# First stage of a four-layer network: g's low-rank part and second products moved ahead of k, and the first load split off

## The chip, the cores and the metric

The kernel runs on the eight cores of one Trainium2 chip. Each core computes 256 of the 512 tokens of one of four batches; two cores share a batch, and the first stage, which is a recurrence over all 512 tokens, is computed by both of them in full. No core sends anything to another. The time is the device time of the slowest core in microseconds (us).

## The reference

Four layers follow each other: a time-mixing and channel-mixing block (RWKV), a cross-attention with an MLP, a grouped attention, and a gated cross-attention. Only the first part of the first layer, the time mixing, is touched. For a normalized input `xa` of 512 tokens by 512 channels:

```python
sx = concatenate([state, xa[:-1]]) - xa
xxx = xa + sx * maa_x
t = tanh(xxx @ maa_w1).reshape(L, 5, 32)             # low-rank part: 5 x 32 columns
m = einsum("lfd,fdc->lfc", t, maa_w2)                # second products, five mixtures
xw, xk, xv, xr, xg = (xa + sx * (maa_f + m_f) for f in "wkvrg")
w = exp(-exp(time_decay + tanh(xw @ decay_w1) @ decay_w2))
r, k, v, g = xr @ Wr.T, xk @ Wk.T, xv @ Wv.T, silu(xg @ Wg.T)
# per head (32 of 16 channels), over time:  out = r . (faaaa * k v^T + s);  s = k v^T + w * s
y = group_norm(out) * g @ Wo.T
```

All of it is float32.

## The kernel before, in words

Every stage is one block in which each engine runs its own list of instructions, written out by hand, and waits on semaphores. The first stage is `time_mix` (from line 165). Channels lie on partitions in four tiles of 128 (`CT`), the 512 tokens along the row. A float32 matmul shows in the trace as two passes of 512 columns.

*SP's queue* (lines 324 to 372) issues, in this order, x, the small constants, the ten loads of `mixing` (low-rank weights of all five mixtures in one load, then g's second weights, the decay's, the second weights of w, k, v and r), the five big weights of 1 MB each (Wk, Wv, Wr, Wg, Wo), and three small loads `keep` for which it waits. Then it copies v's three bfloat16 parts into `vstack`, twelve copies for each tile, each part as soon as ScalarE has it; after the decay's products it loads the first pieces of the next stage's key weights, and once g's last second product is made, the context into the space of the low-rank weights (`early_ctxT`).

*TensorE* (from 559): transposes x; waits for all ten mixing loads; makes the low-rank products t0 (v, w, k, r: 128 columns) and t1 (g: 32 columns), lines 573 to 579; waits until ScalarE has taken the tanh of both; makes the second products of v and w (`mixing_of`, line 590), 64 rows each, v and w at different halves of the array; v's projection (`project`, 603); the second products of k and r; the parts of v (`leave`, 623) between the decay's low-rank products (641); r's last second product; k's projection; the decay's second products (664); three spreads of v (`spread_v`, 675). In the loop over 64 steps come r's projection, g's four second products in steps 1 to 3 (32 rows each, all on the same 32 rows of the array), and from step 4 on (`FIRST_AT`) the projections of the next tile.

*VectorE* forms `sx` and `xxx` (799, 802), then for each second product one shift `(m + maa) * sx` (807), part of the additions of xa (821), and from there on the loop: for step n the product of a spread v with k (829) and a scan along time (839), `update(n + 1)` ahead of `scan(n)`; in steps 2 to 5 it shifts g as well. *GpSimd* does the other additions (377); in the loop, r times the scanned state (416), and behind steps 1 to 4 g's additions. *ScalarE* copies and applies functions. The PSUM banks go round in rings (`Ring`): `work` has four banks and a fixed order of items, in which an item waits until the one four places ahead is drained.

Of the kernel before, what the change touches and what calls it, by code (L numbers as in the profile page):

```python
# [23 lines left out]
P = 128  # L24
# [3 lines left out]
C = 512  # L28
CT = C // P
TT = T // P  # L30
QT = TQ // P
DMA = 16
# [131 lines left out]
def time_mix(nc, x_in, x_all, park, moments, ident, keep, w, constants, cm_w, keys):  # L164


    DM, DD = 32, 64
    NF = 5
    EPS = 1e-5
    NAMES = "wkvrg"  # L170
    W_, K_, V_, R_, G_ = range(NF)
    SHIFTS = [(f, ct) for f in (V_, W_, K_, R_) for ct in range(4)]
    BY_DVE = [(V_, 3), (W_, 2), (W_, 3), (K_, 2), (K_, 3)]
# [8 lines left out]
    with stack:  # L182
# [9 lines left out]
        maa_w2g = maa_w2g[0:DM, :]  # L192
        decay_w1 = decay_w1.rearrange("p (c h d) -> p c h d", c=CT, h=2)
# [23 lines left out]
        rk = [sb(f"rk{i}", [P, T]) for i in range(2)]  # L217
        tanhg = rk[1][0:DM, :]
        wT, kT, vT, rT = (sb(f"{n}T", [P, CT, T]) for n in "wkvr")
# [56 lines left out]
        mix = place.ring("mix", vspread_banks, mix_order)  # L276
        first_v = place.ring("first_v", [yacc_bank], [("v", 0)])

        def ring_of(item):
            return mix if item in mix_order else first_v if item == ("v", 0) else work  # L280

# [7 lines left out]
        ident_loaded, keep_loaded = sem("ident_loaded"), sem("keep_loaded")  # L289
        mix_loaded, ctx_loaded, wk_loaded = sem("mix_loaded"), sem("ctx_loaded"), [sem(f"wk_loaded{i}") for i in range(2)]  # L290
        w_loaded = {n: sem(f"loaded_{n}") for n in weights}
# [17 lines left out]
                 (head_mean[:], constants["head_mean"]), (centre[:], constants["centre"])]  # L309
        mixing = [(maa_w1, w["maa_w1"]), (maa_w2g, w["maa_w2"][4])]  # L310
        for half in range(2):
            mixing += [(decay_w1[:, :, half, :], w["decay_w1"]), (decay_w2[DD * half:DD * (half + 1), :], w["decay_w2"])]
        mixing += [(maa_w2[f][DM * f:DM * (f + 1), :], w["maa_w2"][f]) for f in range(4)]

# [8 lines left out]
        @block.sync  # L323
        def _(sp):
            for tt in range(TT):
                sp.dma_start(x_all[:, tt, :], x_in[tt * P:(tt + 1) * P, :]).then_inc(x_loaded[tt], DMA)
                if tt == 0:
                    sp.dma_start(ident[:], constants["ident"]).then_inc(ident_loaded, DMA)
            for dst, src in small:
                sp.dma_start(dst, src).then_inc(small_loaded, DMA)  # L330
            sp.wait_ge(padded, len(maa_w2))
            for dst, src in mixing:
                sp.dma_start(dst, src).then_inc(mix_loaded, DMA)
            for n in ("Wk", "Wv", "Wr", "Wg", "Wo"):
# [12 lines left out]
            for ct in range(CT):  # L347

                if ct >= 2:
                    last = HD_TM * (ct - 1) - 1  # L350
                    sp.wait_ge(vspread_full[last % NV], last // NV + 1)
                if ct >= 2:
                    load_wk(ct)
                for part in range(3):
                    sp.wait_ge(*((v_parted, 2 * ct + part + 1) if part < 2 else ring_of(("v", ct)).drained(("v", ct))))
                    for g in range(NG_J):
                        sp.dma_start(vstack[ct % 2][32 * part:32 * part + 32, g, :],
                                     vpart[part][32 * g:32 * g + 32, :]).then_inc(v_stacked, DMA)
                if ct == 0:
                    sp.wait_ge(*work.filled(("d2", CT - 1)))  # L360
                    load_wk(0)
                    load_wk(1)
                    sp.wait_ge(*work.filled(("m", 4, CT - 1)))
                    sp.dma_start(early_ctxT, keys["ctxT"][:, :, 0:512]).then_inc(ctx_loaded, DMA)
            for n, (src, done) in cm_w.items():
                heir_of = CM_WEIGHTS[n]
                sp.wait_ge(*work.filled((heir_of[1], CT - 1)))
                sp.dma_start(weights[heir_of], src).then_inc(done, DMA)

        @block.gpsimd  # L370
        def _(pool):
# [7 lines left out]

            for f, ct in BY_POOL:  # L380
                add_own(f, ct, shifted[SHIFTS.index((f, ct)) % len(shifted)])

# [21 lines left out]
            pool.wait_ge(small_loaded, DMA * len(small))  # L404
            put_s0(0)
            for n in range(NS):
                ct, j, g, jj = step_of(n)
# [8 lines left out]
                nc.gpsimd.tensor_tensor(rs[n % NR], rT[:, ct, :], hist[n % NH][:, 0:T], ALU.mult).then_inc(rs_ready, 1)  # L416
                if 1 <= n <= CT:
                    add_own(G_, n - 1, tmp[(n - 1) % 2][:])
                if n % HD_TM == 10:
# [143 lines left out]
        def _(pe):  # L563
            pe.wait_ge(ident_loaded, DMA)
            for tt in range(TT):
                pe.wait_ge(xn_ready, tt + 1)
                for ct in range(CT):
                    last = nc.tensor.transpose(turned_x.bank(ct)[:, tt * P:(tt + 1) * P],
                                               xn[:, tt, ct * P:(ct + 1) * P], ident[:])
                    if tt == TT - 1:  # L570
                        last.then_inc(turned_x.fills(ct), 1)
            pe.wait_ge(mix_loaded, DMA * len(mixing))
            for i, (lo, hi) in enumerate(((0, 4 * DM), (4 * DM, NF * DM))):
                pe.wait_ge(*work.empty(("t", i)))
                for ct in range(CT):
                    pe.wait_ge(xxx_ready, ct + 1)
                    last = nc.tensor.matmul(work.bank(("t", i))[0:hi - lo, :], maa_w1[:, ct, lo:hi], xxx[:, ct, :],
                                            start=ct == 0, stop=ct == CT - 1)
                last.then_inc(work.fills(("t", i)), 1)
            pe.wait_ge(*work.drained(("t", 0)))  # L580
            pe.wait_ge(*work.drained(("t", 1)))

            def mixing_of(f, ct):
# [3 lines left out]
                pe.wait_ge(*ring_of(item).empty(item))  # L587
                cs, rows = slice(ct * P, (ct + 1) * P), slice(2 * DM * (f // 2), 2 * DM * (f // 2 + 1))
                lhs, rhs = (maa_w2[f][rows, cs], tanh4[rows, :]) if f < 4 else (maa_w2g[:, cs], tanhg)
                nc.tensor.matmul(ring_of(item).bank(item)[:], lhs, rhs, start=True, stop=True  # L590
# [87 lines left out]
            def gather_batch(q):  # L678
# [3 lines left out]
                if q == 0:  # L682
                    pe.wait_ge(*first_v.drained(("v", 0)))
                elif NG_J * q % HD_TM == 0:
                    pe.wait_ge(*yacc.empty(ct))
# [47 lines left out]
            for n in range(NS):  # L733
# [40 lines left out]
        def _(dve):  # L774
# [79 lines left out]
            for n in range(NS):  # L854
# [1172 lines left out]
```

## Time and profile before

| | |
|---|---|
| time, median of 2 runs | 848.52 us (847.49 to 849.55) |
| the profiled execution's own time | 848.44 us |
| its span, core 3, the slowest | 846.5 us (the cores: 834.4 to 846.5) |
| PE busy | 784.8 us, 93% |
| DVE busy | 536.4 us, 63% |
| ACT busy | 384.8 us, 45% |
| POOL busy | 211.7 us, 25% |
| the scans of the first stage | 64 of 1272 ns, 81.4 us, from 53.0 on |

PE is TensorE's matmuls, PEld its weight loads, DVE VectorE, ACT ScalarE, POOL GpSimd, SP the queue of SyncE. Busy shares are means over stages with different limits; the first stage is the first 180 us or so. The trace is of core 3, unless another is named. In a row of a timeline the columns are start (us), duration (us), engine, line, operation, what is written and read, shapes, and the number of instructions merged (`x4`); in brackets the idle time of that engine just before, and what ended it.

### The profile page before, as it was taken

How to read it: one execution, taken by the hardware profiler on the slowest of the kernel's cores; microseconds unless marked ns; L12 is line 12 of the kernel's file. 1: busy time of each engine (PE TensorE's matmuls, PEld its weight loads, DVE VectorE, ACT ScalarE, POOL GpSimd, SP SyncE). 2: the span in 40 equal slices, each digit the busy share in tenths (PEclk: the TensorE clock that was granted, in tenths of full speed). 3: DMA queues.
4: the chain of work that ended last, by engine and by line, in shares of the span. 5: the costliest groups of instructions: out<-in, count | busy, mean ns of one | idle time of the engine just before them, and what ended most of it. 6: DMA issues, size and time to landing. Idle time of an engine off the chain costs nothing. (4 is left out here: it accounts for less than half of the span.)

```text
span 846.5 us, 12004 instructions; the slowest of 8 cores (834.4 to 846.5 us)
## 1 busy us (share of the span) xinstructions
PE 784.8 (93%) x4292; PEld 431.1 (51%) x4292; DVE 536.4 (63%) x1022; ACT 384.8 (45%) x662; POOL 211.7 (25%) x332
## 2 busy tenths in 40 slices
PE   4899999987999999999988999899999999999996
PEld 2333333323444544666655845566666654546663
DVE  5569999957146414888841132499999844338882
ACT  4131244142202201888972210289999821117882
POOL 0349778760000210322101000613300000203300
PEclk9999999998999999999999899889999999999999
DMA  8421105004302340768764703673200020606740
GB/s 229 162 55 54 31 19 162 1 0 121 129 5 95 78 95 1 152 134 158 180 202 124 262 1 102 104 184 52 37 15 2 1 57 1 124 1 137 158 81 26
DMA packets 26377, 74.71 MB, mean 88 GB/s; under 512 B 7728, under 2 KB 12208, under 8 KB 22608
## 3 DMA queue, kind: packets, MB, share of 16 engines
q0 software_dynamic: 9728, 29.37, 18.1%
q1 hardware_dynamic: 16592, 44.59, 17.9%
q8 instruction: 35, 0.57, 0.3%
q14 instruction: 22, 0.18, 0.1%
HBM read 42.48 MB, written 0.52 MB: 51 GB/s over the span
## 5 line engine op out<-in xcount | busy, mean ns | idle before, releaser
L839 DVE TENSOR_TENSOR_SCAN tm_hist<-tm_wT,tm_state_s,tm_vspread 128x512 f32<-128x512 f32 x64 | 81.4, 1272 | 0.0
L1694 DVE CUSTOM_DVE_ANT_0 park<-a2x_score,a2x_mask_add 128x1024 f32<-128x1024 f32 x64 | 78.0, 1220 | 4.3 <-PE a2x_score L1515 2.5
L1399 ACT ACTIVATE park<-park,a2x_least 128x1024 f32<-128x1024 f32 x64 | 73.5, 1149 | 12.7 <-DVE a2x_least L1694 12.6
L1529 PE MATMUL a2x_turn<-ident,park 128*128 128x128 f32 x512 | 72.1, 284 | 0.7 <-ACT a_early L1242 0.7
L1529 PEld LDWEIGHTS a2x_turn<-ident,park 128*128 128x128 f32 x512 | 56.1, 143 | 25.8 <-issue 23.8
L1399 ACT ACTIVATE a1x_probs<-a1x_probs,a1x_least 128x1536 f32<-128x1536 f32 x32 | 50.3, 1571 | 37.7 <-DVE a1x_least L1701 37.7
L1529 PE MATMUL a1x_turn<-ident,a1x_probs 128*128 128x128 f32 x384 | 59.7, 279 | 3.9 <-DVE a_early L1244 2.9
L1529 PEld LDWEIGHTS a1x_turn<-ident,a1x_probs 128*128 128x128 f32 x384 | 42.4, 140 | 26.5 <-issue 20.5
L829 DVE TENSOR_TENSOR tm_vspread<-tm_vspread,tm_kT 128x512 f32<-128x512 f32 x64 | 43.6, 683 | 12.3 <-PE tm_vspread L675 12.0
L1325 POOL DMA_DIRECT2D a1x_k_stack<-park x32 | 18.0, 569 | 122.2 <-PE a1x_score L1515 88.4
L1244 DVE COPY a_early<-a2x_turn 128x512 f32<-128x512 f32 x64 | 44.0, 687 | 5.6 <-PE a2x_turn L1529 5.5
L416 POOL TENSOR_TENSOR tm_xn<-tm_rT,tm_hist 128x512 f32<-128x512 f32 x32 | 41.4, 1295 | 20.2 <-DVE tm_hist L839 12.3
L1399 ACT ACTIVATE a3x_probs<-a3x_probs,a3x_least 128x1024 f32<-128x1024 f32 x32 | 36.6, 1144 | 21.7 <-DVE a3x_least L1694 21.7
L1242 ACT ACTIVATE a_early<-a1x_turn 128x512 f32<-128x512 f32 x64 | 38.0, 598 | 18.5 <-PE a1x_turn L1529 17.8
L1515 PE MATMUL a1x_score<-a1x_k_stack,a1x_q_stack 128*128 128x512 f32 x96 | 45.0, 479 | 1.0 <-DVE a1x_v L1678 1.0
L1646 DVE TENSOR_TENSOR park<-park,a_high_bits 128x512 uint32<-128x512 uint32 (+1 forms) x30 | 18.6, 620 | 42.1 <-ACT park L1384 19.1
L1694 DVE CUSTOM_DVE_ANT_0 a3x_probs<-a3x_score,a3x_mask_add 128x1024 f32<-128x1024 f32 x32 | 39.1, 1223 | 8.7 <-PE a3x_score L1515 8.6
L416 POOL TENSOR_TENSOR tm_sx<-tm_rT,tm_hist 128x512 f32<-128x512 f32 x32 | 41.0, 1283 | 7.7 <-DVE tm_hist L839 7.7
L1694 DVE CUSTOM_DVE_ANT_0 a1x_probs<-a1x_score,a1x_mask_add 128x512 f32<-128x512 f32 x64 | 41.3, 683 | 0.9 <-PE a1x_score L1515 0.9
L1242 ACT ACTIVATE a_early<-a2x_turn 128x512 f32<-128x512 f32 x64 | 38.1, 596 | 7.8 <-PE a2x_turn L1529 7.5
L1529 PE MATMUL a3x_turn<-ident,a3x_probs 128*128 128x128 f32 x256 | 39.5, 279 | 1.7 <-DVE a3x_v L1680 1.0
L1325 POOL DMA_DIRECT2D a3x_k_stack<-park x32 | 16.8, 538 | 91.2 <-PE a3x_score L1515 55.7
(338 smaller groups left out, 1536.4 us busy)
## 6 DMA issues: line engine op xcount, KB each, us to landing
a1x_k_stack<-park POOLq DMA_DIRECT2D x32, 384.0 KB, 6.6
a3x_k_stack<-park POOLq DMA_DIRECT2D x32, 256.0 KB, 4.5
park<-in_mlp_w SPq DMA_DIRECT2D x6, 1024.0 KB, 14.5
a_early<-in_ctxT SPq DMA_DIRECT2D x2, 2048.0 KB, 12.7
a_early<-in_a_wq SPq DMA_DIRECT2D x3, 1024.0 KB, 16.5
x_all<-in_a_wo SPq DMA_DIRECT2D x3, 1024.0 KB, 6.6
a_early<-in_a_wk SPq DMA_DIRECT2D x2, 1024.0 KB, 11.2
a_early<-in_a_wv SPq DMA_DIRECT2D x2, 1024.0 KB, 17.9
```

The lines of the kernel that those rows point to most:

```text
L416: nc.gpsimd.tensor_tensor(rs[n % NR], rT[:, ct, :], hist[n % NH][:, 0:T], ALU.mult).then_inc(rs_ready, 1)
L829: nc.vector.tensor_tensor(vspread_banks[n % NV][:], vspread_banks[n % NV][:], kT[:, ct, :], ALU.mult).then_inc(kv_made, 1)
L839: nc.vector.tensor_tensor_scan(hist[n % NH][:, 1:T + 1], wT[:, ct, :], vspread_banks[n % NV][:], state_s[:, ct, j:j + 1], ALU.mult, ALU.ad ...
L1242: nc.scalar.activation(dst, src, ACT.Copy).then_inc(turn_p.frees((n, c)), 1)
L1244: nc.vector.tensor_copy(dst, src).then_inc(turn_p.frees((n, c)), 1)
L1325: pool.dma_start(k_stack[at % NKS][to:to + HD], k_part[part][rows:rows + HD, :, h:h + KW, :]).then_inc(k_stacked[at % NKS], DMA)
L1399: nc.scalar.activation(prob[n % NSM][:], prob[n % NSM][:], ACT.Exp, scale=-1.0, bias=least[:, n % NSM, at:at + 1], accum_out=den[:, n:n + ...
L1515: last = nc.tensor.matmul(score.bank((n, piece))[:, lo:lo + 512], q_stack[g % NSTACK][rows, h, qs], k_stack[at % NKS][rows, c, h % KW, :], ...
L1529: last = nc.tensor.transpose(turn_p.bank((n, c))[:, i * P:(i + 1) * P], prob[n % NSM][:, kt * P:(kt + 1) * P], ident[:])
L1646: nc.vector.tensor_tensor(high.bitcast(U32), low.bitcast(U32), bits, ALU.bitwise_and).then_inc(high_ready, 1)
L1694: nc.vector.tensor_tensor_reduce(out=prob[n % NSM][:, lo:hi], in0=score.bank((n, c))[:, 0:hi - lo], in1=add, scale=S_SCALE, scalar=3e38, o ...
```

## The change

- The low-rank weights get 256 columns a tile in place of 160: 128 for v, w, k and r, and g's 32 four times over, so that g's low-rank product t1 has 128 rows, four equal groups of 32. g's second weights are laid on four groups of 32 rows, one group for each channel tile.
- The load for t0 goes out first and has a semaphore of its own. The eight other mixing loads follow, then Wv, then eight loads for g (four of 128 partitions by 4 by 32 floats, four of 32 partitions by 128 floats), then Wk, Wr, Wg, Wo.
- TensorE starts t0 on the first load alone, goes on to the second products of v and w after t0's tanh, and makes t1 behind them, ahead of v's projection, waiting for g's loads. g's four second products come behind r's last one and ahead of k's projection, each on its own 32 rows; the last of them goes to the bank that held v's first projection.
- VectorE's four shifts and GpSimd's four additions of g come in front of the loop. The next tile's projections in the first 16 steps start at step 3 in place of 4.

The core of the diff:

```diff
-        ends = [0, CT * NF * DM, CT * NF * DM + C, CT * NF * DM + C + CT * 2 * DD]
+        ends = [0, CT * 8 * DM, CT * 8 * DM + C, CT * 8 * DM + C + CT * 2 * DD]
...
-        FIRST_AT = {0: 4, 1: 0, 2: 0}
+        FIRST_AT = {0: 3, 1: 0, 2: 0}
...
-        order = [("t", 0), ("t", 1)] + m_of(V_) + m_of(W_, [3]) + m_of(K_) + [("d1",), ("k", 0)]
-        order += [("d2", ct) for ct in range(CT)] + [("r", 0)] + m_of(G_)
+        order = [("t", 0)] + m_of(V_) + m_of(W_, [3]) + [("t", 1)] + m_of(K_) + [("d1",)] + m_of(G_, range(3))
+        order += [("k", 0)] + [("d2", ct) for ct in range(CT)] + [("r", 0)]
...
+        mixing_g = [(maa_w1[:, :, DM * (4 + ct):DM * (5 + ct)], w["maa_w1"][:, :, 4 * DM:5 * DM]) for ct in range(CT)]
+        mixing_g += [(maa_w2g[DM * ct:DM * (ct + 1), ct * P:(ct + 1) * P], w["maa_w2"][4][:, ct * P:(ct + 1) * P])
+                     for ct in range(CT)]
...
+            sp.dma_start(maa_w1[:, :, 0:4 * DM], w["maa_w1"][:, :, 0:4 * DM]).then_inc(t_loaded, DMA)
             sp.wait_ge(padded, len(maa_w2))
             for dst, src in mixing:
                 sp.dma_start(dst, src).then_inc(mix_loaded, DMA)
-            for n in ("Wk", "Wv", "Wr", "Wg", "Wo"):
+            sp.dma_start(weights["Wv"], w["Wv"]).then_inc(w_loaded["Wv"], DMA)
+            for dst, src in mixing_g:
+                sp.dma_start(dst, src).then_inc(g_loaded, DMA)
+            for n in ("Wk", "Wr", "Wg", "Wo"):
...
+            pe.wait_ge(t_loaded, DMA)
+            low_rank_of_mixtures(0)
+            pe.wait_ge(mix_loaded, DMA * len(mixing))
             pe.wait_ge(*work.drained(("t", 0)))
-            pe.wait_ge(*work.drained(("t", 1)))
...
                 mixing_of(W_, ct)
+            pe.wait_ge(g_loaded, DMA * len(mixing_g))
+            low_rank_of_mixtures(1)
             project("v", 0)
...
             mixing_of(R_, CT - 1)
+            pe.wait_ge(*work.drained(("t", 1)))
+            for ct in range(CT):
+                mixing_of(G_, ct)
             project("k", 0)
...
-                if n in (1, 2):
-                    mixing_of(G_, n - 1)
-                if n == 3:
-                    mixing_of(G_, 2)
-                    mixing_of(G_, 3)
...
-                if 2 <= n < 2 + CT:
-                    dve.wait_ge(mixed_by_pool, len(BY_POOL) + max(0, n - 3))
-                    shift(G_, n - 2, tmp[n % 2][:])
```

## Rows read from the trace of the kernel before

**Rows 1.** Timeline of TensorE, 12 to 64 us.

```profile
16.31 8.78 PE L577 MATMUL tm_work<-tm_mixed_g,tm_low_rank_w 128*128 128x512 f32 x16 [3.50 <-DMA tm_hist<-in_tm_maa_w]
25.81 0.67 PE L590 MATMUL tm_work<-tm_tanh,tm_hist 64*128 64x512 f32 x1 [0.72 <-issue]
...
28.46 1.16 PE L590 MATMUL tm_work<-tm_tanh,tm_hist 64*128 64x512 f32 x4
31.89 5.37 PE L603 MATMUL tm_yacc<-tm_mixed_v,park 128*128 128x512 f32 x8 [2.27 <-POOL tm_mixed_v L377]
...
44.79 1.12 PE L590 MATMUL tm_vspread<-tm_tanh,tm_hist 64*128 64x512 f32 x2
45.84 3.70 PE L603 MATMUL tm_work<-tm_mixed_k,park 128*128 128x512 f32 x8
...
55.58 1.98 PE L590 MATMUL tm_work<-tm_rk,tm_low_rank_w 32*128 32x512 f32 x4
```

**Rows 2.** Timeline of VectorE, 12 to 76 us.

```profile
14.07 0.75 DVE L802 SCALAR_TENSOR_TENSOR tm_mixed_g<-tm_sx,tm_columns,tm_xaT 128x512 f32<-128x512 f32 x1
...
18.24 0.75 DVE L802 SCALAR_TENSOR_TENSOR tm_mixed_g<-tm_sx,tm_columns,tm_xaT 128x512 f32<-128x512 f32 x1
...
51.82 1.30 DVE L829 TENSOR_TENSOR tm_vspread<-tm_vspread,tm_kT 128x512 f32<-128x512 f32 x2 [5.05 <-PE tm_vspread L675]
53.02 1.27 DVE L839 TENSOR_TENSOR_SCAN tm_hist<-tm_wT,tm_state_s,tm_vspread 128x512 f32<-128x512 f32 x1
...
57.92 0.70 DVE L829 TENSOR_TENSOR tm_vspread<-tm_vspread,tm_kT 128x512 f32<-128x512 f32 x1 [1.85 <-PE tm_vspread L675]
...
68.56 1.27 DVE L839 TENSOR_TENSOR_SCAN tm_hist<-tm_wT,tm_state_s,tm_vspread 128x512 f32<-128x512 f32 x1
...
70.33 1.27 DVE L839 TENSOR_TENSOR_SCAN tm_hist<-tm_wT,tm_state_s,tm_vspread 128x512 f32<-128x512 f32 x1
```

**Rows 3.** Busy us of PE, PEld, DVE, ACT, POOL; PEclk, DMA share, GB/s.

```profile
68.56:84.67 16.11, 16.07 (x56) 5.99 (x53) 16.04 (x20) 2.97 (x5) 15.03 (x22) 1.00 0.10 28
```

**Rows 4.** Timeline of SP's queue, 0 to 70 us.

```profile
6.86 0.91 SPq L333 DMA_DIRECT2D tm_low_rank_w<-in_tm_maa_w  x2
...
12.47 0.42 SPq L335 DMA_DIRECT2D park<-in_tm_Wk  x1
...
16.93 0.46 SPq L337 DMA_DIRECT2D mlp_columns<-in_mlp_columns  x1
38.47 2.43 SPq L357 DMA_DIRECT2D tm_vstack<-tm_vhigh  x4
```

**Rows 5.** DMA issues, 0 to 60 us: queue, count, KB each, us to landing.

```profile
park<-in_tm_Wk SPq DMA_DIRECT2D x1, 1024.0 KB, 7.6
...
tm_vstack<-tm_vhigh SPq DMA_DIRECT2D x4, 32.0 KB, 1.9
...
mlp_columns<-in_mlp_columns SPq DMA_DIRECT2D x1, 10.0 KB, 16.2
```

**Rows 6.** Timeline of ScalarE, 12 to 60 us.

```profile
21.58 0.60 ACT L464 ACTIVATE tm_tanh<-tm_work 128x512 f32<-128x512 f32 x1 [5.04 <-PE tm_work L577]
25.13 0.59 ACT L464 ACTIVATE tm_rk<-tm_work 32x512 f32<-32x512 f32 x1 [2.95 <-PE tm_work L577]
```

**Rows 7.** Timeline of GpSimd, 12 to 66 us.

```profile
56.46 1.26 POOL L416 TENSOR_TENSOR tm_xn<-tm_rT,tm_hist 128x512 f32<-128x512 f32 x1 [7.94 <-ACT tm_rT L479]
```

**Rows 8.** Busy time by engine, 34 to 36 us, core 3.

```profile
34.00:36.00 2.00, 2.00 (x4) 0.69 (x3) 1.71 (x3) 0.00 (x0) 0.56 (x1) 0.50 0.00 0
```

**Rows 9.** The same stretch on core 0.

```profile
core 0 of [0, 1, 2, 3, 4, 5, 6, 7], span 846.4 us
...
34.00:36.00 2.00, 2.00 (x6) 0.92 (x5) 2.00 (x4) 0.00 (x0) 1.69 (x2) 1.00 0.00 0
```

**Rows 10.** DMA packets, 10 to 14 us; then packets, MB, share of 16 engines.

```profile
DMA packets 1435, 0.90 MB, mean 224 GB/s; under 512 B 1140, under 2 KB 1140, under 8 KB 1435
...
q1 hardware_dynamic: 1435, 0.90, 96.1%
```

More of the change, by code:

```diff
@@ L171, in time_mix @@
     W_, K_, V_, R_, G_ = range(NF)
-    SHIFTS = [(f, ct) for f in (V_, W_, K_, R_) for ct in range(4)]
+    SHIFTS = [(f, ct) for f in (V_, W_, K_, R_, G_) for ct in range(4)]
     BY_DVE = [(V_, 3), (W_, 2), (W_, 3), (K_, 2), (K_, 3)]
@@ L276, in time_mix @@
         mix = place.ring("mix", vspread_banks, mix_order)
-        first_v = place.ring("first_v", [yacc_bank], [("v", 0)])
+        in_yacc = [("v", 0), ("m", G_, CT - 1)]
+        first_v = place.ring("first_v", [yacc_bank], in_yacc)
         def ring_of(item):
-            return mix if item in mix_order else first_v if item == ("v", 0) else work
+            return mix if item in mix_order else first_v if item in in_yacc else work
         vspread_full = [sem(f"vspread_full{i}") for i in range(NV)]
@@ L289, in time_mix @@
         ident_loaded, keep_loaded = sem("ident_loaded"), sem("keep_loaded")
-        mix_loaded, ctx_loaded, wk_loaded = sem("mix_loaded"), sem("ctx_loaded"), [sem(f"wk_loaded{i}") for i in range(2)]
+        t_loaded, mix_loaded, g_loaded, ctx_loaded = sem("t_loaded"), sem("mix_loaded"), sem("g_loaded"), sem("ctx_loaded")
+        wk_loaded = [sem(f"wk_loaded{i}") for i in range(2)]
         w_loaded = {n: sem(f"loaded_{n}") for n in weights}
@@ L309, in time_mix @@
                  (head_mean[:], constants["head_mean"]), (centre[:], constants["centre"])]
[L310 removed]
+        mixing = [(maa_w2[f][DM * f:DM * (f + 1), :], w["maa_w2"][f]) for f in range(4)]
         for half in range(2):
             mixing += [(decay_w1[:, :, half, :], w["decay_w1"]), (decay_w2[DD * half:DD * (half + 1), :], w["decay_w2"])]
[L313 removed]
+        mixing_g = [(maa_w1[:, :, DM * (4 + ct):DM * (5 + ct)], w["maa_w1"][:, :, 4 * DM:5 * DM]) for ct in range(CT)]
+        mixing_g += [(maa_w2g[DM * ct:DM * (ct + 1), ct * P:(ct + 1) * P], w["maa_w2"][4][:, ct * P:(ct + 1) * P])
+                     for ct in range(CT)]
         def step_of(n):
@@ L362, in _ @@
                     load_wk(1)
-                    sp.wait_ge(*work.filled(("m", 4, CT - 1)))
+                    sp.wait_ge(*first_v.filled(("m", G_, CT - 1)))
                     sp.dma_start(early_ctxT, keys["ctxT"][:, :, 0:512]).then_inc(ctx_loaded, DMA)
@@ L378, in add_own @@
                                         ).then_inc(mixed_by_pool, 1)
-            for f, ct in BY_POOL:
+            for f, ct in BY_POOL[:-CT]:
                 add_own(f, ct, shifted[SHIFTS.index((f, ct)) % len(shifted)])
@@ L405, in _ @@
             put_s0(0)
+            for f, ct in BY_POOL[-CT:]:
+                add_own(f, ct, shifted[SHIFTS.index((f, ct)) % len(shifted)])
             for n in range(NS):
@@ L571, in _, with low_rank_of_mixtures @@
                         last.then_inc(turned_x.fills(ct), 1)
-            pe.wait_ge(mix_loaded, DMA * len(mixing))
-            for i, (lo, hi) in enumerate(((0, 4 * DM), (4 * DM, NF * DM))):
+            def low_rank_of_mixtures(i):
                 pe.wait_ge(*work.empty(("t", i)))
@@ L576, in _ @@
                     pe.wait_ge(xxx_ready, ct + 1)
-                    last = nc.tensor.matmul(work.bank(("t", i))[0:hi - lo, :], maa_w1[:, ct, lo:hi], xxx[:, ct, :],
+                    last = nc.tensor.matmul(work.bank(("t", i))[:], maa_w1[:, ct, 4 * DM * i:4 * DM * (i + 1)], xxx[:, ct, :],
                                             start=ct == 0, stop=ct == CT - 1)
                 last.then_inc(work.fills(("t", i)), 1)
+            pe.wait_ge(t_loaded, DMA)
+            low_rank_of_mixtures(0)
+            pe.wait_ge(mix_loaded, DMA * len(mixing))
             pe.wait_ge(*work.drained(("t", 0)))
-            pe.wait_ge(*work.drained(("t", 1)))
             def mixing_of(f, ct):
@@ L587, in mixing_of @@
                 pe.wait_ge(*ring_of(item).empty(item))
-                cs, rows = slice(ct * P, (ct + 1) * P), slice(2 * DM * (f // 2), 2 * DM * (f // 2 + 1))
-                lhs, rhs = (maa_w2[f][rows, cs], tanh4[rows, :]) if f < 4 else (maa_w2g[:, cs], tanhg)
+                cs = slice(ct * P, (ct + 1) * P)
+                rows = slice(DM * ct, DM * (ct + 1)) if f == G_ else slice(2 * DM * (f // 2), 2 * DM * (f // 2 + 1))
+                lhs, rhs = (maa_w2g[rows, cs], tanhg[rows, :]) if f == G_ else (maa_w2[f][rows, cs], tanh4[rows, :])
                 nc.tensor.matmul(ring_of(item).bank(item)[:], lhs, rhs, start=True, stop=True
```

7 lines of the change are left out of this document (2 added, 5 removed).

## The prediction

> **What bounds the kernel now.** I read the timeline first, not the chain of waits: followed back from the end, that chain stays inside the last attention and never reaches the first stage, where the whole change lies. The first stage hangs on one thing, the row of 64 scans on VectorE: whatever lets the first scan start earlier, or the early ones follow closer, moves the stage's end, and every later stage starts at that end. In the timeline of TensorE [rows 1] the reader is to see a serial front: the low-rank products (16 passes from 16.31), the second products of v and w from 25.81, an idle 2.27 us, v's projection at 31.89. In that of VectorE [rows 2], the first scan at 53.02, and then its pace: once it runs freely one scan follows the other after 1.77 us (68.56 to 70.33), but the first six steps take 15.54 us (53.02 to 68.56) where six free ones take 10.62. In the steps that follow, VectorE is busy 16.04 of 16.11 us, and TensorE 16.07 [rows 3]: both full, which matters for a rival.
>
> **The change part by part,** on core 3's own execution (848.44 us, span 846.5; the median of the two runs, 848.52, is 0.08 above it).
>
> *First load on its own.* The first products waited for ten loads and began at 16.31 [rows 1]; their first operand is ready at 14.07 + 0.75 = 14.82 [rows 2]. The load that they now wait for is the first of the ten, issued at about 6.86 [rows 4]; the next big load of the queue, Wk, took 7.6 us [rows 5], so it is there by 14.5 at the latest. Start 14.87, a gain of 1.44 if t0 takes as long as before: 5.27 us from 16.31 to its tanh at 21.58 [rows 6]. The last operand comes at 18.99 [rows 2], 1.1 us ahead of that end, so it doesn't stretch it. Unknown is when the clock rises: a pass at full clock takes 3.70 / 8 = 0.46 us [rows 1], at half twice that; eight at half take 7.4 us, 0.7 later than now. Bounds -0.7 and +1.44; I take **1.4**, as the same eight passes from a like start took 5.27.
>
> *g's low-rank part behind the mixtures.* From the first tanh to the first second product now lie 25.81 - 21.58 = 4.23 us, with g's eight passes and its tanh in them. Afterwards only t0's tanh is left, 0.60 and the 0.09 between 25.13 + 0.59 and 25.81 [rows 1, 6]: **3.5** gained, the mixtures start at about 20.9 and end at 28.46 + 1.16 - 4.9 = 24.7. There g's eight passes (25.13 - 21.58 = 3.55) and a restart of the array (0.2, next paragraph) meet the idle 2.27 in front of v's projection [rows 1]: 1.5 stick out, **-1.5**. Its tanh (0.59) lies beside v's projection; the last k mixture waits for the bank that it frees, behind v's projection.
>
> *g's second products in front of k.* Four matmuls of 32 rows at different row groups. That products on separate row groups run side by side the trace shows for two: the eight of v and w, 16 passes, took 28.46 + 1.16 - 25.81 = 3.81 us, while eight passes of full height took 3.70 [rows 1]. One such item between two others cost 45.84 - 44.79 = 1.05: two passes and about 0.2 of restart. If all four run side by side they cost **-1.05**; if none do, as the two at a time on the same 32 rows from 55.58 (1.98 us) [rows 1], twice 1.98. I take 1.05, as their row groups are as separate as those of v and w; the end of 3.96 stays for the range. The Trainium skill (TensorEngine Tiling (Array Packing), Key Properties) says that changing the tiling mode drains TensorE, which speaks against one more change of mode here; by that rule the item bears a drain, and the 1.05 of the row has one in it.
> VectorE's four shifts of g (0.75 each, as the like operation at 18.24) come in front of the first update, where VectorE waits 5.05 us for TensorE [rows 2]: 3.0 are covered. GpSimd's four adds (1.26 each, taken from the like multiplication) lie in the 7.94 us in which it waits for r [rows 7]: 5.0 are covered. If this cover went, the first scan would move by what sticks out.
>
> *Out of the loop.* TensorE's second products of g (from 55.58) held up the spread that VectorE waits 1.85 us for at 57.92, and each of four steps carried a shift besides [rows 1, 2]. With both gone, the six steps should take 10.62: **+4.9**. r's projection ends by 55.58, before the second scan ends, so it takes the place of no wait. The first projections of the next tile move one step ahead; count and order stay, cost nothing while TensorE stays ahead of VectorE.
>
> *v's projection and the clock.* On core 3 it ran partly at half clock (0.50 at 34 to 36 us) behind the idle 2.27 us, 5.37 us instead of 3.70 [rows 1, 8]. With TensorE busy there the 1.7 would come back. But core 0, 0.1 us shorter, shows 1.00 [rows 9] and has nothing to get back, and the time is that of the slowest core. I take **0**; 1.7 stays for the range.
>
> *SP's queue.* One load fewer stands ahead of the big ones, so Wv, now the first, lands where Wk did: 12.47 + 7.6 = 20.1 [rows 4, 5]. Behind it come eight loads for g; four of them gather 128-byte pieces, 2048 packets in all. Per packet the trace bounds this: 1435 packets in 4 us at 96.1% of 16 engines are 43 ns each at a mean of 627 bytes [rows 10]; by bytes alone a 128-byte one would take 9. The 2048 over 16 engines take 1.1 to 5.5 us; I take the middle, 3.3. g's weights land at 23.4 (21.2 to 25.6) against 24.7 when TensorE wants them: **0**, at worst -0.9. Everything behind moves by the same 3.3, and SP waits for the last small load (16.93 + 16.2 = 33.1, then 36.4) before it may stack v's parts: three times 2.43 of issue and 1.9 to land [rows 4, 5] give 45.6. They are needed for the update at 51.82 - 2.35 = 49.5 (47.8 with the clock's 1.7): covered, by about 2 us at the tightest. Wk comes behind g's loads and lands, with its own 7.6 at most, by 31, long before k's projection. The load of the context only follows all these, and waits for less than before.
>
> Sum: 1.4 + 3.5 - 1.5 - 1.05 + 4.9 = **7.25 us; 848.44 - 7.25 = 841.2**.
>
> **The rivals.**
> - *The loads of g come late.* TensorE stands at the new wait and v's projection, k, the decay and the scans are queued behind it. At 60 ns a packet g's weights land at 20.1 + 7.7 = 27.8, 3.1 late: gain 4.2, **844.3**. Against it: the 43 ns. Chance 0.12.
> - *g's four products run in turn, and the clock falls in v's projection on the slowest core.* 2.9 + 1.7 lost: gain 2.65, **845.8**. Against it: the row of the eight mixtures, and TensorE's gap that closes. 0.08.
> - *TensorE becomes the bound in the steps behind the sixth.* It was full there already [rows 3], and now gets no pause before. One to two steps of 1.77 are lost: **843.0 to 844.7**. Against it: the same work in as many steps, one step earlier. 0.08.
> - *Slower: the same wait for g's weights, dear.* It decides from the price at which they are 7.25 late, landing at 32: 11.9 us for 2048 packets on 16 engines, 93 ns each. At 100 ns, 12.8 us: 8.2 late, **849.4**. The trace's 43 ns is under half of that. The Trainium skill (DMA: Bandwidth & Descriptors, Specifications) says that below 512 bytes a transfer is done by read-modify-write; by that rule a piece costs more than its bytes. The trace allows for it: 1140 of the 1435 packets behind the 43 ns are such. 0.03.
> - *The change does not do what it says:* something else holds the first scans at their time, **848.4**. Against it: every idle gap named has its releaser in a row. 0.03.
>
> **How the numbers follow.** The forecast has what is left, 0.66, and the time is its own, 841.2. The low end takes the clock's 1.7 more and 2 for the spread of the runs (847.49 to 849.55): 837.5. The high end reaches to the second rival, 845.5. Left out are slower, no change and the edges. About 2% is what a measurement of this kernel can tell from no change; 2% is 17 us, and no case reaches it: the whole front with the first six steps is 68.56 us, and no part of it outside the sum is touched. Within 2%: 0.98; 0.01 on either side.
>
> **What would show it.** In the changed kernel's timeline: the first products near 14.9, the first tanh near 20.2, the second products near 20.9, g's eight passes right behind them without a wait on a load, v's projection near 28.5, the four products of g within 1.1 us, the first scan near 50.7, the seventh 10.6 after it, and the rest of the trace moved by about 7 us. A wait of TensorE on the load into the low-rank weights, SP's stacking of v later than the spread needs it, or scans more than 1.8 us apart at steps 2 to 15 would make the prediction wrong.

## The result, and the profile after

The changed kernel takes 842.89 us (median of 11 runs, 841.07 to 859.89) where the kernel before takes 848.52 (median of 10): a ratio of 0.9928, 95% interval 0.9916 to 0.9941, so some 6.1 us less. The forecast was 841.2, its range 837.5 to 845.5. By the bound of 2% this is no change; the interval says that it is a small gain. Comparisons of times leave out runs in which one die ran at a lower clock than the other; on two of the chips used below hardly a run was free of that, and from those two, but for one ratio (two matmuls ahead of t0), only traces are used.

The profiled execution took 843.49 us, 4.95 less than the one before; its span, again that of core 3, is 841.5, that of core 0 839.8.

TensorE's timeline of the changed kernel, core 3, answers to [rows 1]:

```profile
15.34 6.53 PE L584 MATMUL tm_work<-tm_mixed_g,tm_low_rank_w 128*128 128x512 f32 x8 [2.38 <-DVE tm_mixed_g L813]
22.60 0.66 PE L601 MATMUL tm_work<-tm_tanh,tm_hist 64*128 64x512 f32 x1 [0.73 <-issue]
...
25.25 1.14 PE L601 MATMUL tm_work<-tm_tanh,tm_hist 64*128 64x512 f32 x4
26.32 3.70 PE L584 MATMUL tm_work<-tm_mixed_g,tm_low_rank_w 128*128 128x512 f32 x8
29.86 4.24 PE L614 MATMUL tm_yacc<-tm_mixed_v,park 128*128 128x512 f32 x8
...
42.24 1.12 PE L601 MATMUL tm_vspread<-tm_tanh,tm_hist 64*128 64x512 f32 x2
43.29 0.71 PE L601 MATMUL tm_work<-tm_rk,tm_low_rank_w 32*128 32x512 f32 x3
43.31 0.69 PE L601 MATMUL tm_yacc<-tm_rk,tm_low_rank_w 32*128 32x512 f32 x1
...
44.36 3.70 PE L614 MATMUL tm_work<-tm_mixed_k,park 128*128 128x512 f32 x8
...
49.91 0.82 PE L691 MATMUL tm_vspread<-tm_vstack,tm_spread 96*128 96x512 bf16 x3
```

Four things are to be seen. t0 now waits for VectorE (`<-DVE`), no longer for a load. The second products begin 0.69 us behind the tanh at 21.91 (ScalarE, below). g's t1 at 26.32 waits for no load, and the idle 2.27 us in front of v's projection are gone. g's four second products lie side by side, 43.29 to 44.36.

```profile
21.91 0.60 ACT L471 ACTIVATE tm_tanh<-tm_work 128x512 f32<-128x512 f32 x1 [5.01 <-PE tm_work L584]
```

VectorE's timeline, core 3, answers to [rows 2]:

```profile
50.34 1.30 DVE L840 TENSOR_TENSOR tm_vspread<-tm_vspread,tm_kT 128x512 f32<-128x512 f32 x2 [3.09 <-PE tm_vspread L691]
51.55 1.27 DVE L850 TENSOR_TENSOR_SCAN tm_hist<-tm_wT,tm_state_s,tm_vspread 128x512 f32<-128x512 f32 x1
...
62.17 1.27 DVE L850 TENSOR_TENSOR_SCAN tm_hist<-tm_wT,tm_state_s,tm_vspread 128x512 f32<-128x512 f32 x1
...
65.50 0.70 DVE L840 TENSOR_TENSOR tm_vspread<-tm_vspread,tm_kT 128x512 f32<-128x512 f32 x1 [0.29 <-PE tm_vspread L691]
...
72.93 0.70 DVE L840 TENSOR_TENSOR tm_vspread<-tm_vspread,tm_kT 128x512 f32<-128x512 f32 x1 [0.25 <-PE tm_vspread L691]
...
80.62 1.27 DVE L850 TENSOR_TENSOR_SCAN tm_hist<-tm_wT,tm_state_s,tm_vspread 128x512 f32<-128x512 f32 x1
```

The first scan comes 1.47 us earlier (53.02 before). The seventh starts 10.62 us behind it, as a free row would. VectorE still waits 3.09 us ahead of the first update, so g's four shifts found the cover that they were to have. The next ten steps take 80.62 - 62.17 = 18.45 us, where they took 17.88: VectorE now waits twice for a spread. The last scan starts 5.82 us earlier. It stands in core 3's timelines as follows, before and then now:

```profile
178.73 1.27 DVE L839 TENSOR_TENSOR_SCAN tm_hist<-tm_wT,tm_state_s,tm_vspread 128x512 f32<-128x512 f32 x1
```
```profile
172.91 1.27 DVE L850 TENSOR_TENSOR_SCAN tm_hist<-tm_wT,tm_state_s,tm_vspread 128x512 f32<-128x512 f32 x1
```

SP's queue, core 3, and its wait in the first 60 us (us in total, times, longest) answer to [rows 4], and two rows of the DMA issues to [rows 5]:

```profile
12.75 8.85 SPq L340 DMA_DIRECT2D tm_low_rank_w<-in_tm_maa_w  x8
21.64 0.42 SPq L342 DMA_DIRECT2D park<-in_tm_Wk  x1
...
26.05 0.64 SPq L344 DMA_DIRECT2D mlp_columns<-in_mlp_columns  x1
38.78 2.44 SPq L364 DMA_DIRECT2D tm_vstack<-tm_vhigh  x4
...
44.49 2.44 SPq L364 DMA_DIRECT2D tm_vstack<-tm_vlow  x4
```
```profile
SPq L364 <- DMA mlp_columns<-in_mlp_columns: 3.5, 1, 3.5
```
```profile
tm_vstack<-tm_vlow SPq DMA_DIRECT2D x4, 32.0 KB, 1.9
...
mlp_columns<-in_mlp_columns SPq DMA_DIRECT2D x1, 10.0 KB, 12.7
```

The eight loads of g keep the queue for 8.85 us, so Wk goes out at 21.64 and the last small load lands at 26.05 + 12.7 = 38.75. For that one SP stands 3.5 us with v's first part ready. The last part lands at 44.49 + 2.44 + 1.9 = 48.8, 1.1 us ahead of the spread at 49.91.

The 8.85 us are not spread evenly. The four loads of 128-byte pieces take 3.76 us, from 12.75 to 16.51; of the four loads of 32 rows, which are alike, the first takes 3.66 us and the three others 1.34 together:

```profile
16.55 3.66 SPq L340 DMA_DIRECT2D tm_low_rank_w<-in_tm_maa_w  x1
```
```profile
20.26 1.34 SPq L340 DMA_DIRECT2D tm_low_rank_w<-in_tm_maa_w  x3
```

On all 48 cores of the six traces with these eight loads it is the same fifth load, at 2.7 to 4.5 us. Here it ends at 20.2, about when the first of g's loads lands (12.75 + 7.3 = 20.0). So the number of its pieces does not explain it. That the queue was full and had to wait would fit, but no run shows it.

Busy time by engine of the changed kernel, core 3 and then core 4 (PE, PEld, DVE, ACT, POOL; PEclk, DMA share, GB/s):

```profile
31.00:37.00 6.00, 6.00 (x18) 2.35 (x17) 2.74 (x5) 1.08 (x2) 1.06 (x2) 0.81 0.99 334
38.00:54.00 16.00, 16.00 (x48) 6.37 (x48) 11.39 (x17) 7.09 (x13) 9.82 (x11) 1.00 0.19 47
```
```profile
core 4 of [0, 1, 2, 3, 4, 5, 6, 7], span 832.9 us
...
32.00:46.00 14.00, 14.00 (x39) 5.05 (x38) 7.71 (x12) 2.97 (x6) 6.24 (x6) 0.81 0.50 152
```

A granted clock of 0.81 has come into the front, on all eight cores: it begins between 29.9 and 31.8 us and lasts 6.9 us on die 0 and 15.2 us on die 1; on die 0 it comes back at 54 us for some 6 us. Before, no core showed it in the first stage. On core 3 the forecast had the first scan 2.35 us earlier, not 1.47. What 0.81 has to do with the difference, and what the slow start of t0 has, is taken apart in the table further down.

### The profile page after: what moved, and what is told of

The parts are those of the page before. It is cut to its first block and busy times, and to the rows that moved or that the text cites. A ratio compares the mean times of both kernels' runs of the same rounds, so it can differ in the third digit from the quotient of the medians.

```text
span 841.5 us, 12012 instructions; the slowest of 8 cores (831.6 to 841.5 us)
## 1 busy us (share of the span) xinstructions
PE 782.7 (93%) x4292; PEld 431.0 (51%) x4292; DVE 536.4 (64%) x1022; ACT 384.6 (46%) x662; POOL 211.8 (25%) x332
## 5 line engine op out<-in xcount | busy, mean ns | idle before, releaser
L1537 PE MATMUL a1x_turn<-ident,a1x_probs 128*128 128x128 f32 x384 | 60.4, 282 | 3.6 <-DVE a_early L1252 2.5
```

Of the source, the lines that this page charges most:

```text
L1537: last = nc.tensor.transpose(turn_p.bank((n, c))[:, i * P:(i + 1) * P], prob[n % NSM][:, kt * P:(kt + 1) * P], ident[:])
```

## The experiments

Each is the changed kernel with the edit shown, unless said otherwise. Stretches are compared on cores whose clock is 1.00 there.

**g back in the loop.** The second products, shifts and additions of g go back into the steps, with the start of the next tile's projections; the four groups of 32 rows stay.

```diff
-        SHIFTS = [(f, ct) for f in (V_, W_, K_, R_, G_) for ct in range(4)]
+        SHIFTS = [(f, ct) for f in (V_, W_, K_, R_) for ct in range(4)]
-        FIRST_AT = {0: 3, 1: 0, 2: 0}
+        FIRST_AT = {0: 4, 1: 0, 2: 0}
...
+                if n in (1, 2):
+                    mixing_of(G_, n - 1)
```

> The changed kernel with one part undone: g's four second products, VectorE's shifts and GpSimd's additions of g stand again in steps 1 to 5 of the loop, and the next tile's projections start at step 4; the loads, the order of the low-rank parts and the four row groups stay. Theory A (the six first steps carry 4.9 us of the gain, the new front only about 1.5, because TensorE's granted clock is lower there): the first scan comes 1.1 us earlier than in the changed kernel, the first six steps take 15.5 us again in place of 10.6, the steps behind lose their 0.6; 842.9 + 4.9 - 0.6 - 1.1 = 846.1 us, 0.997 of before. Theory B (the front brings nothing at all, everything comes from the loop): no faster than before, 848.5.

VectorE's timeline of this kernel, core 6:

```profile
47.59 1.27 DVE L854 TENSOR_TENSOR_SCAN tm_hist<-tm_wT,tm_state_s,tm_vspread 128x512 f32<-128x512 f32 x1
...
51.63 0.70 DVE L844 TENSOR_TENSOR tm_vspread<-tm_vspread,tm_kT 128x512 f32<-128x512 f32 x1 [1.00 <-PE tm_vspread L688]
...
61.95 1.27 DVE L854 TENSOR_TENSOR_SCAN tm_hist<-tm_wT,tm_state_s,tm_vspread 128x512 f32<-128x512 f32 x1
```

The first six steps take 61.95 - 47.59 = 14.36 us. Of the 4.91 gained there, 14.36 - 10.62 = 3.74 come from leaving the loop, and at most 15.53 - 14.36 = 1.17 would have come from the row groups alone. The wait at 51.63 is the one of 57.92 [rows 2], 1.00 instead of 1.85. The rest of the 1.17 is not shown to be the row groups' doing: core 3 of the kernel before, which took 15.53, had a clock of 0.50 from 60.4 to 63.8 us and waited once more for a spread there (0.23 at 63.09), and core 6 here was at 1.00 throughout.

**The same 32 rows for g's four products.**

```diff
-                rows = slice(DM * ct, DM * (ct + 1)) if f == G_ else slice(2 * DM * (f // 2), 2 * DM * (f // 2 + 1))
+                rows = slice(0, DM) if f == G_ else slice(2 * DM * (f // 2), 2 * DM * (f // 2 + 1))
```

> The changed kernel with all of g's second weights on the same 32 rows, so that its four second products take one row group of the array one after the other. Theory A (four row groups run side by side, and TensorE is the path to the first scan there): they take 3.5 to 4.0 us in place of 1.07, the first scan is 2.4 to 2.9 us later, 845.3 to 845.8 us. Rival: the side by side of the trace is only how ends are shown, or something else holds k's projection: same time as the changed kernel, 842.9.

TensorE's timeline, core 5:

```profile
40.99 2.84 PE L601 MATMUL tm_work<-tm_rk,tm_low_rank_w 32*128 32x512 f32 x6
43.67 1.02 PE L601 MATMUL tm_yacc<-tm_rk,tm_low_rank_w 32*128 32x512 f32 x2
44.62 3.70 PE L614 MATMUL tm_work<-tm_mixed_k,park 128*128 128x512 f32 x8
```

From 40.99 to 44.62 are 3.63 us, against 1.07: the row groups are worth 2.56 us ahead of k. That is a factor of 3.4. The Trainium skill (TensorE: Matmul & The Clock Gate, Measured speedup vs the span model) has 3.07 for four row tiles of 32; the 1.07 here speaks for somewhat more. The 2.56 us reach the first scan whole: on this core it starts 30.95 us behind the first tanh (20.85 to 51.80), where 28.39 pass with the four row groups (the control below).

**Two loads in place of g's eight** (the weights laid out beforehand, so that whole rows are moved).

```diff
-        mixing_g = [(maa_w1[:, :, DM * (4 + ct):DM * (5 + ct)], w["maa_w1"][:, :, 4 * DM:5 * DM]) for ct in range(CT)]
-        mixing_g += [(maa_w2g[DM * ct:DM * (ct + 1), ct * P:(ct + 1) * P], w["maa_w2"][4][:, ct * P:(ct + 1) * P])
-                     for ct in range(CT)]
+        mixing_g = [(maa_w1[:, :, 4 * DM:8 * DM], w["maa_w1"][:, :, 4 * DM:8 * DM]), (maa_w2g[:, 0:P], w["maa_w2g"])]
```

> The changed kernel with the weights laid out in memory as the tiles want them: one load of 512-byte pieces for g's four copies in place of four of 128-byte pieces, and one load for its second weights in place of four; everything else as it is. Theory A (TensorE never waited for g's loads, and SP's late queue was covered): SP's big loads are issued 7 us earlier and v's parts are stacked as soon as they are made, but the first scan and the time stay within 0.5 us, 842.9. Theory C (SP's queue, held up by 8.9 us of issuing for g, sets when the spreads can start): the first scan 1 to 3 us earlier and the time 840 to 842.

On that chip all eight cores fell to 0.81 at 31 to 34 us and stayed there for some 160 us, so the time tells nothing of the loads. What the edit does is read in the later kernels.

**t1 in front again**, with the two loads: t1 right behind t0, g's loads ahead of Wv.

```diff
             low_rank_of_mixtures(0)
+            pe.wait_ge(g_loaded, DMA * len(mixing_g))
+            low_rank_of_mixtures(1)
             pe.wait_ge(mix_loaded, DMA * len(mixing))
             pe.wait_ge(*work.drained(("t", 0)))
+            pe.wait_ge(*work.drained(("t", 1)))
```

> The same packed loads, put ahead of Wv, and g's low-rank product and its tanh back in front of the second products of v and w, as before the change; g's second products stay in front of k on four row groups. Theory A: the mixtures start 3.5 us later, v's projection 2.3 us later, 842.9 + 2.3 = 845.2; TensorE idles again in front of v's projection, and the granted clock of 0.81 behind it goes, which may give back up to 0.6. Theory B (the place of g's low-rank part is worth nothing): as packed.

TensorE's timeline, core 0:

```profile
15.47 8.92 PE L582 MATMUL tm_work<-tm_mixed_g,tm_low_rank_w 128*128 128x512 f32 x16 [2.22 <-DVE tm_mixed_g L811]
25.28 0.67 PE L602 MATMUL tm_work<-tm_tanh,tm_hist 64*128 64x512 f32 x1 [0.89 <-ACT tm_rk L469]
...
31.36 1.10 PE L615 MATMUL tm_yacc<-tm_mixed_v,park 128*128 128x512 f32 x2 [2.27 <-POOL tm_mixed_v L382]
```

The idle 2.27 us are back, with their old releaser. From the first tanh to the first scan this core takes 30.88 us (20.99 to 51.87). With t1 behind, the same stretch at full clock takes 28.39 (the control below, the five of eight cores on which no load is waited for), so the move of t1 is worth 2.5 us; the sum had 3.5 - 1.5 = 2.0. The control's core 0, ScalarE and VectorE, 51.06 - 22.67 = 28.39:

```profile
22.67 0.60 ACT L471 ACTIVATE tm_tanh<-tm_work 128x512 f32<-128x512 f32 x1 [4.13 <-PE tm_work L584]
```
```profile
51.06 1.27 DVE L850 TENSOR_TENSOR_SCAN tm_hist<-tm_wT,tm_state_s,tm_vspread 128x512 f32<-128x512 f32 x1
```

No core of packed_t1_front showed 0.81 in the front. On three of its eight cores v's projection ran partly at half clock again and took 5.37 us.

**The same kernel on another chip,** beside a kernel of before in which three matmuls fill the idle 2.27 us:

> The packed loads with g's low-rank part back in front of the second products of v and w, for its time. Theory A: on a chip where the changed kernel gets 0.81 in the front, the 3.6 us that the mixtures are later and the 1.2 less in front of v's projection leave 2.4 us of loss, and the full clock gives about 1.2 back: 842.9 + 1.2 = 844.1, ratio to before 0.995. Theory B (the place of g's low-rank part is worth nothing): as the changed kernel, 0.993.

```diff
+            pe.wait_ge(*turned_x.drained(CT - 1))
+            for cols in (512, 512, 128):
+                nc.tensor.matmul(yacc_bank[:, 0:cols], maa_w1[:, 0, 0:4 * DM], xxx[:, 0, 0:cols], start=True, stop=True)
             project("v", 0)
```

> The kernel before with one thing added: two and a quarter extra products of 128 columns, about 2.2 us, of values that nobody reads, in the idle 2.27 us in front of v's projection; nothing else. Theory A (a TensorE that is full from the second products through v's projection makes the die grant only 0.81 of the clock): a stretch of 0.81 appears on the cores in the first stage, at 30 to 35 us, where the kernel before has none; v's projection and the products behind it take longer, the first scan comes 0.5 to 2.7 us later than with a full clock, and the 0.50 behind the idle time is gone; time 848.5 to 850.5. Rival (the 0.81 of the changed kernel comes from g's 128 columns or from another part of it): no 0.81 there, time 848.5 or, with the 0.50 gone, up to 1 us less.

Busy time of t1_front on core 0 and of before_filled on core 3:

```profile
37.00:50.00 13.00, 13.00 (x34) 4.71 (x31) 9.18 (x14) 1.88 (x4) 9.00 (x10) 0.81 0.13 32
```
```profile
36.00:46.00 10.00, 10.00 (x30) 3.80 (x29) 7.57 (x12) 2.97 (x6) 4.75 (x5) 1.00 0.12 32
```

Closing the idle time in the kernel before brings no 0.81 into the front. Nor does any core show the half clock in v's projection, but the kernel before had it on two of eight cores only, so this run by itself does not show that the filling took it away. All traces together say more: with the idle 2.27 us open, 5 of 24 cores had the half clock there (2 of 8 before, 3 of 8 in packed_t1_front, 0 of 8 in t1_front), and with it closed none of 88. Leaving it open, with t1 in front, brought 0.81 at 36 us on six of eight cores, and on none on the chip before. So the closed gap is not enough to bring 0.81, and the order of the work does not decide it either: the same kernel shows both.

**v's parts one step later in the loop,** against the theory that in the steps from the eighth on it is the matmul of `leave` that holds up a spread.

```diff
-        LEAVE_AT = {(ct, at + 5 + 2 * part): part for ct, at in FIRST_AT.items() for part in range(2)}
+        LEAVE_AT = {(ct, at + 5 + (ct == 0) + 2 * part): part for ct, at in FIRST_AT.items() for part in range(2)}
```

> The changed kernel with one thing moved: in the first 16 steps the two subtractions that part v stand in steps 9 and 11 again, as before the change, in place of 8 and 10. Theory A (the 0.6 us lost between the seventh and the seventeenth scan is TensorE's work in step 8 and 12, above all the subtraction that came into step 8 with a gather, a projection and a key product): those ten steps take 17.9 to 18.1 us in place of 18.45, time 842.5. Rival (the loss is the lead that TensorE no longer has, whatever stands in which step): 18.45 and the same time.

The ten steps still take 18.45 us; the two longer intervals only change from 2.16 and 2.12 to 1.95 and 2.34. That theory fell. The run showed something else, which the edit did not bring about, as it lies ahead of the steps that were changed. At full clock the end of v comes earlier but SP's queue does not, and on five of eight cores the first spread waits for it. TensorE's timeline and SP's wait, core 6:

```profile
49.54 0.81 PE L691 MATMUL tm_vspread<-tm_vstack,tm_spread 96*128 96x512 bf16 x3 [1.66 <-DMA tm_vstack<-tm_vlow]
```
```profile
SPq L364 <- DMA mlp_columns<-in_mlp_columns: 5.9, 1, 5.9
```

**Two matmuls ahead of t0,** while TensorE waits for its first operand.

```diff
+            for cols in (512, 128):
+                nc.tensor.matmul(work.bank(("t", 0))[:, 0:cols], ident[:], xn[:, 0, 0:cols], start=True, stop=True)
             pe.wait_ge(t_loaded, DMA)
             low_rank_of_mixtures(0)
```

> The changed kernel with one and a quarter extra products of the identity, 2.1 us, that nobody reads, in the idle time of TensorE between the transposes of x and the first low-rank products. Theory A (the first term was missed because the eight passes ran at half clock almost to their end, and the clock rises by what TensorE did before): the clock is full by the second or third pass, the last pass waits for its operand alone, the first tanh comes at about 20.3 on all cores in place of 20.5 to 21.9, time 0.5 to 1 us less, 842.2. Rival (the clock rises when it rises): no change of the first tanh, same time.

From the first product of t0 to its tanh every core takes 5.24 us (5.2 to 6.8 in the kernels without it). It was given back: on core 0 the first spread waited 2.35 us for the load of v, and on five more 0.55 to 2.68 us; four cores ran most of the scans at 0.81. The time was 1.0108 of the kernel before (1.0064 to 1.0151). The four cores with 0.81 took 839.3 to 843.8 us in the trace and the four others 823.7 to 828.0, so the ratio measures that clock, and what the edit is worth by itself it does not tell.

**The control, and the two loads with the key products moved.** On one chip: the changed kernel again, the two loads with the next stage's key products one step later in three of four cases, and both with the two matmuls ahead of t0.

```diff
-        KEYS_AT = {(0, 8): (0, 0), (0, 10): (0, 1), (0, 12): (0, 2), (0, 15): (0, 3)}
+        KEYS_AT = {(0, 9): (0, 0), (0, 11): (0, 1), (0, 13): (0, 2), (0, 15): (0, 3)}
```

> The changed kernel once more, beside the two below on the same chip. Theory A' (the front is TensorE's path as far as the decay's second products; behind them the first spread waits, where the clock is full, for v's parts, which SP stacks late because it waits for the last small load behind g's loads; steps 8 to 12 lose 0.57 us of TensorE's lead): from the copy of k to the first scan 3.45 us where the granted clock was 0.81 ahead of it, and up to 5.2 where it was 1.00; ten steps of 18.45 behind the seventh scan; ratio to before 0.993.

> The changed kernel with the packed loads, and the first tile's key products in steps 9, 11, 13 and 15 in place of 8, 10, 12 and 15, so that one of them leaves the stretch from step 8 to 12. Theory A': SP stacks v's parts as soon as they are made, the first scan comes 3.45 us behind the copy of k on every core with a full clock; the ten steps behind the seventh scan take 17.7 to 17.9 us in place of 18.45; 0.6 to 2.5 us faster than the changed kernel, ratio to before 0.991 to 0.992. Rival (the clock's share decides, and what SP does is covered): no earlier than the changed kernel but for the 0.6.

> The same with the one and a quarter extra products ahead of the first low-rank products. Theory A': the first tanh 5.3 us behind the start of the first products on all cores, in place of 5.3 to 6.8; 0.5 us more gained, ratio to before 0.990 to 0.992. Rival (the denser front trips 0.81 sooner and gives it back): first scan as in packed_keys or later.

On this chip no core showed 0.81 in the front. The changed kernel took 828.43 and 830.59 us, the kernel before 835.79 and 837.88: 7.3 us apart on two runs each. That is the forecast's sum, but no trace of the kernel before was taken on this chip, and the control's t0 took 5.7 to 6.7 us and its ten steps 18.45, so the terms are not those of the forecast. packed_keys took 0.9894 of before (0.9841 to 0.9947), packed_warm_keys 0.9888 (0.9857 to 0.9920).

VectorE's timeline of packed_keys, core 3:

```profile
60.05 1.27 DVE L848 TENSOR_TENSOR_SCAN tm_hist<-tm_wT,tm_state_s,tm_vspread 128x512 f32<-128x512 f32 x1
...
77.81 1.27 DVE L848 TENSOR_TENSOR_SCAN tm_hist<-tm_wT,tm_state_s,tm_vspread 128x512 f32<-128x512 f32 x1
```

The ten steps from the seventh scan take 17.76 us, 17.76 or 17.77 on all eight cores, where the control takes 18.45 or 18.46 on all eight. The 0.57 lost there, and 0.1 more, were the key products' place: in the changed kernel two key passes, once with a part of v besides, stand in one step ahead of its spread. The two loads, which packed_keys has as well, are not the reason: with them alone, on a full clock, the ten steps took 18.45 on all eight cores (packed_t1_front).

TensorE, SP and ScalarE of packed_warm_keys, core 3:

```profile
12.73 2.04 PE L587 MATMUL tm_work<-tm_xn,ident 128*128 128x512 f32 x4
15.01 1.10 PE L582 MATMUL tm_work<-tm_mixed_g,tm_low_rank_w 128*128 128x512 f32 x2 [0.23 <-DVE tm_mixed_g L813]
...
47.00 0.82 PE L691 MATMUL tm_vspread<-tm_vstack,tm_spread 96*128 96x512 bf16 x3
```
```profile
12.75 0.55 SPq L338 DMA_DIRECT2D tm_low_rank_w<-in_tm_maa_w  x1
13.34 1.01 SPq L338 DMA_DIRECT2D tm_low_rank_w<-in_tm_maa_w2g  x1
14.39 0.78 SPq L340 DMA_DIRECT2D park<-in_tm_Wk  x1
```
```profile
20.24 0.60 ACT L469 ACTIVATE tm_tanh<-tm_work 128x512 f32<-128x512 f32 x1 [3.67 <-PE tm_work L582]
```

t0 to its tanh takes 20.24 - 15.01 = 5.23 us here, now at VectorE's pace (every operand is waited for). Wk goes out at 14.39 instead of 21.64, and the first spread waits for no load: from k's copy to the first scan 3.45 us pass on each of the eight cores in both packed kernels. The last scan starts at 172.1 us on the mean core of the control, at 170.7 in packed_keys and at 170.1 in packed_warm_keys. In the times, the mean of the control's two is 829.5 us, that of packed_keys 828.0 and that of packed_warm_keys 827.5; what the two matmuls add, 0.5 us, is inside the intervals.

**The best version again,** on another chip.

> The same kernel as packed_warm_keys, for a second interval on another draw of runs. If its ratio of 0.9888 holds, the new interval should lie below the 0.9928 of the changed kernel: 0.985 to 0.991, and in the trace the first tanh 5.27 to 5.5 us behind the first low-rank product, the first scan 28.4 us behind the tanh wherever the clock stays full, the ten steps behind the sixth 17.77 us. The rival, that the three additions only move the front and the clock takes it back, expects 0.991 to 0.994.

The ratio to the kernel before is 0.9892 (0.9875 to 0.9910), below the interval of the changed kernel, 0.9916 to 0.9941: some 9 us under the kernel before. Part of the distance to the changed kernel may be the chip, as the changed kernel's interval comes from one on which it ran at 0.81 in the front; on the control's chip the two kernels were 2.0 us apart. Every core takes 5.24 us for t0 and 17.75 to 17.77 for the ten steps, and none shows 0.81 in the front.

## Why the prediction came out as it did

The time came out inside the range, 1.7 us above the forecast, and g's moves did what was said of them. Other terms did not come out: what t0's start and the ten steps cost was in part paid back by v's projection, which the sum had put at nothing. That so little is left over is partly luck. On core 3, in the order of the sum, in us gained:

| step | forecast | measured | from |
|---|---|---|---|
| t0's own load, to the first tanh | +1.4 | -0.33 | 21.58, 21.91 |
| tanh to the first second product | +3.5 | +3.54 | 4.23, 0.69 |
| t1 in the gap ahead of v's projection | -1.5 | -1.18 | 6.08, 7.26 |
| v's projection | 0 | +1.13 | 5.37, 4.24 |
| k and r mixtures, decay's first products | 0 | -0.61 | 7.53, 8.14 |
| g's four second products | -1.05 | -1.07 | 43.29 to 44.36 |
| first six steps | +4.9 | +4.91 | 15.53, 10.62 |
| the ten steps behind | 0 | -0.57 | 17.88, 18.45 |
| last scan | +7.25 | +5.82 | 178.73, 172.91 |

- **The three moves of g** were sized rightly, each to a third of a us, and each was taken apart by a run: the place of t1, 2.5 at full clock against 2.0 (packed_t1_front), the loop, 3.74 of the 4.9 (g_in_loop), the row groups, 2.56 (g_same_rows). The Trainium skill (TensorEngine Tiling (Array Packing), Key Properties) speaks of a drain at a change of tiling mode; the whole item with its change took 1.07, so the price is inside that, as the row of 1.05 had it.
- **t0's own load** was mis-sized. The load did come early, and TensorE waited for VectorE alone. But the operand was ready at 15.19 in this execution and not at 14.82, and the eight passes took 6.57 us and not 5.27. The prediction took the kinder of its two bounds; the granted clock was full from 21.1 us on, 5.8 behind the start, before from 19.4, 3.1 behind. On the mean of the eight cores the first tanh came 0.68 us earlier. The runs with two matmuls ahead show the missing part: 5.23 or 5.24 on 22 of 24 cores (warm, packed_warm_keys and its repetition). That is VectorE's pace, so the 5.27 of the sum was next to the least that a start on the first operand allows.
- **v's projection at 0** was mis-sized: it measured +1.13 on core 3, the core that sets the time. The prediction had the mechanism, the half clock that went away with the gap, and put it at nothing as another core had nothing to get back. Not foreseen was the clock of 0.81, which took 0.54 of the 1.67 there and 0.61 behind it, and 2.7 us of the front on die 1 (first tanh to first scan 31.1 against 28.39), which does not set the time.
- **The steps behind the sixth** are the third rival in small: TensorE was late twice, by 0.29 and 0.25. Two scans stand 2.16 and 2.12 us apart, at steps 8 and 12, and more than 1.8 at steps 2 to 15 was by the prediction's own words a sign of its being wrong. Its argument against it, the same work in as many steps, overlooked which products share a step.
- **SP's queue** was right in its outcome and wrong in its size. The prediction priced the packets, and the price lay in the queue: 8.85 us of issue for eight loads, 38.75 for the last small load against 36.4, 48.8 for v against 45.6. The 128-byte packets were cheap, 13 ns each by the trace's records, where the prediction took about 26. That g's weights landed at 23.3 (the last issued at 21.18, 2.1 us to land), against 23.4 in the forecast, is luck. The Trainium skill (Perfetto Trace Analysis, What "DMA-bound" means) says that such a slice on an issuing engine is the making of descriptors and not the moving of data; the rows agree in part, as the slice of 3.66 us is not explained by its descriptors, which are as many as in the slices of 0.42. The cover for v's parts, too, was there by luck, because the clock was low; at full clock it failed on five of eight cores, by up to 1.66 us (leave_later), and on three in the control, by up to 0.16.
- **From the last scan to the end** 0.8 of the 5.82 us were lost on core 3, whose span is 5.0 shorter. Where, no run was made to tell; it stays open.

**Open** is what brings 0.81 into the front. The changed kernel showed it on all eight cores on one chip and on none on another, t1_front on none and on six; filling the gap of the kernel before did not bring it.

## What to carry to other kernels

Before moving work into a gap, ask what else the queue behind it carries: here the eight small loads cost the queue 8.85 us, hidden only as long as the compute in front was slow. A loop that is full on two engines at once is decided by which extra products share one step, and moving three of them by one step gave back all that was lost. Where an engine stands idle ahead of a serial front, a few useless matmuls there can be cheaper than a slow start, once nothing else is late: here the last scan came 0.6 us earlier on the mean core, too little to be told from nothing in the time.

## What the hardware showed that was not expected

- A granted clock of 0.81, neither of the two levels of 1.2 and 2.4 GHz, from 30 us on, held for 6.9, 15.2 or some 160 us. It did not always take a whole die: in t1_front cores 0 and 1 showed it while cores 2 and 3 stayed at 1.00, and in g_same_rows cores 6 and 7 while 4 and 5 did. On core 3 of the changed kernel it ended while TensorE stayed busy 16.00 of 16.00 us (38 to 54 us, above), and came back from 54.5 to 60.0.
- SP took 8.85 us to issue eight loads of small pieces, where Wk of 1 MB took 0.42. One of them took 3.66 (2.7 to 4.5 on the 48 cores traced), and the three like it 0.42 or 0.43 each on every core.
- Four matmuls on four row groups took 1.07 us, the same four on one group 3.63.
